# Attention with one 32-row group of TensorE per head, maxima one quad further ahead, batch 0 without the trip through DRAM

## The diff under test

- A head's 32 rows are used alone: `qx` and `kx` hold four heads on four groups of 32 partitions, and every fill and score contracts the 32 rows of its head at `tile_position=(32 * head, 0)`. The head of a fill differs from that of the score ahead of it. The zero-padded copies `qa`, `qb`, `ka`, `kb` are gone, and one load of a quad serves both passes (a ring of 6).
- The maxima run two quads ahead of the scores instead of a batch ahead, 12 fills for 10 score steps of a quad, and go straight into `qx` by a DMA from SBUF to SBUF.
- Batch 0 is projected straight into head rows by widened weights (`wqx`, `wkx`), with no store and reload. The projections of batches 1 to 3 ride inside the body of the batch before.
- Normalising moves from DVE to ACT, and the broadcast adds of bv and bo become a bias of an activation and one two-row matmul. The rows of h2 for DRAM come from POOL, not from a transpose back.
- One block instead of two; loops are unrolled; the constants of the sort are made in the attention, as are the two-part biases of the experts, now two rows instead of 128.

```diff
-    FILLS = [[(0, 3, 0)], [(1, 3, 0)], [(0, 2, 0), (0, 0, 384)], [(1, 2, 0), (1, 0, 384)],
-             [(2, 3, 0)], [(3, 3, 0)], [(2, 2, 0), (2, 0, 384)], [(3, 2, 0), (3, 0, 384)],
-             [(0, 1, 0), (2, 1, 256)], [(1, 1, 0), (3, 1, 256)]]
+    FILLS = [(h, ((3, 0),)) for h in (2, 3, 0, 1)] + [(h, ((2, 0), (0, 384))) for h in (2, 3, 0, 1)] + [
+        (h, ((1, 0),)) for h in (1, 3, 0, 2)]
+    FILL_AT = [(n,) for n in range(8)] + [(8, 9), (10, 11)]
...
-                def rowmax_fill(b, q, f):
...
-                    for head, tile, col in FILLS[f]:
-                        mm = pe.matmul(fill_bank(b, q, f)[:, col:col + P * (tile + 1)], qa[:, q % 2, head, tile * P:(tile + 1) * P],
-                                       ka[:, q % 2, 0:P * (tile + 1)], start=True, stop=True, skip_group_check=True)
+            def fill(g, f):
...
+                head, parts = FILLS[f]
+                at = slice(HEAD * head, HEAD * (head + 1))
+                for n, (tile, col) in enumerate(parts):
+                    mm = pe.matmul(X[:, f % 3, col:col + P * (tile + 1)], qx[at, r, tile * P:(tile + 1) * P], kx[at, r, 0:P * (tile + 1)],
+                                   start=(n == 0), stop=True, tile_position=(HEAD * head, 0), skip_group_check=True)
...
-                        mm = pe.matmul(S[:, BANKS[NU * q + u], col:col + T - P * ch], kb[:, q, ch * P:(ch + 1) * P],
-                                       qb[:, q, head, ch * P:T], start=True, stop=True, skip_group_check=True)
+                return pe.matmul(S[:, (NU * g + u) % 3, col:col + T - P * ch], kx[at, g % RING, ch * P:(ch + 1) * P],
+                                 qx[at, g % RING, ch * P:T], start=(n == 0), stop=True,
+                                 tile_position=(HEAD * head, 0), skip_group_check=True)
...
+            for f in range(NF):
+                fill(0, f)
...
+            for f in range(NF):
+                fill(1, f)
...
+            for g in range(G):
+                for u in range(NU):
+                    scores(g, u)
+                    if g + 2 < G:
+                        for f in FILL_AT[u]:
+                            fill(g + 2, f)
+                    if g > 0 and u % 2 == 1 and u < 9:
+                        values(g - 1, u // 2)
+                    if u >= 8:
+                        scores_second(g, u)
+                    use_of_M(g, u)
...
+            def first_rows(n):
+                q, key = n // 2, n % 2
...
+                pe.matmul(FIRST_BANKS[n % 4], wide[:, P * q:P * (q + 1)], hT[:], start=True, stop=True).then_inc(first_ps, 1)
...
+            def max_rows(g):
+                sp.wait_ge(max_lo, g + 1)
+                for half in range(2):
+                    sp.dma_start(qx[MAX_ROW + half:P:HEAD, g % RING, :].bitcast(F32).rearrange("j (t p) -> j t p", p=P),
+                                 max_out[:, g % 2, half, :].bitcast(F32)).then_inc(max_saved[g % 2], 16)
```

More of the change, by code:

```diff
@@ L73, in build @@
     PLACE = {(h, ch): u * 512 + col for u, parts in enumerate(UNITS) for h, ch, col in parts}
-    NS = NU // 2
     PV_ORDER = [(0, 1), (1, 3), (3, 3), (2, 4)]
[L81 to L89, removed]
+    FILLS = [(h, ((3, 0),)) for h in (2, 3, 0, 1)] + [(h, ((2, 0), (0, 384))) for h in (2, 3, 0, 1)] + [
+        (h, ((1, 0),)) for h in (1, 3, 0, 2)]
+    FILL_AT = [(n,) for n in range(8)] + [(8, 9), (10, 11)]
+    NF = len(FILLS)
+    AFTER = [sum(len(parts) for _, parts in FILLS[:n + 1]) for n in range(NF)]
+    NMAX = AFTER[-1]
+    assert NMAX == 16 and NF % 3 == 0
     CHOICES = 2
@@ new lines, in build @@
+        mbq = sb("mbq", [P, 4])
+        mbk = sb("mbk", [P, 4])
+        half_neg = sb("half_neg", [P, NT])
+        one = sb("one", [P, 1])
+        wqs, wks, wvs, wos = (sb(n, [P, C]) for n in ("wqs", "wks", "wvs", "wos"))
+        gws = sb("gws", [P, E])
+        gate_b_all = sb("gate_b_all", [P, E])
+        gam_all, bet_all, lng_all, lnb_all = (sb(n, [P, C]) for n in ("gam_all", "bet_all", "lng_all", "lnb_all"))
+        sil = sb("sil", [P, 3, B])
+        silu = sb("silu", [P, B])
+        modc = sb("modc", [P, 4, B])
@@ new lines, in build, with early @@
+        two_ones = sb("two_ones", [2, P], F32R)
+        part_no = sb("part_no", [P, 1])
+        def early(at, n):
+            return probs[:, 0, at:at + n]
+        wqx, wkx = early(0, 4 * P), early(4 * P, 4 * P)
+        pieces = [early((8 + 4 * n) * P, T).bitcast(F32R) for n in range(4)]
+        silu_wide = late[:, 0].rearrange("p (b c) -> p b c", b=B)
+        wmods = late[:, 1:3].rearrange("p n t -> p (n t)")[:, 0:6 * C]
+        bias_lo = late[0:2, 3, :].bitcast(F32R)
+        b1_raw, b2_raw = w1s[0:2, 0:E * F], w2s[0:2, 0:E * C + TT * C]
@@ new lines, in build @@
+        order = sb("order", [P, E])
+        euler = sb("euler", [P, NT])
+        later = sb("later", [P, P], BF16)
+        ones = sb("ones", [P, P], BF16)
+        lane = sb("lane", [P, P], BF16)
+        tile_no = sb("tile_no", [P, TILES])
+        steps = sb("steps", [P, NT])
+        goes_on = sb("goes_on", [P, E * NT])
+        spare = sb("spare", [P, TILES])
+        pair_no = sb("pair_no", [P, PAIRS], BF16)
+        top = sb("top", [P, 9, NT])
+        n_tiles, tile_end, tile_start = (sb(n, [P, E]) for n in ("n_tiles", "tile_end", "tile_start"))
@@ new lines, in build, with room, take @@
+        owner_i = sb("owner_i", [1, TILES], I32)
+        take_from = sb("take_from", [P, TILES], I32)
+        put_to = sb("put_to", [P, TILES], I32)
+        x_t = sb("x_t", [P, 2, P])
+        f_stats = sb("f_stats", [P, NT, 6])
+        f_mv = sb("f_mv", [P, NT, 2])
+        f_vare, f_rstd_t, f_shift_t = (sb(n, [P, NT]) for n in ("f_vare", "f_rstd_t", "f_shift_t"))
+        def room(buf):
+            at = 0
+            def take(shape, dt=F32):
+                nonlocal at
+                n = math.prod(shape)
+                words = n if dt in (F32, F32R, I32) else (n + 1) // 2
+                v = buf[:, at:at + words]
+                at += words
+                if dt is not F32:
+                    v = v.bitcast(dt)
+                if len(shape) > 1:
+                    names = "abcd"[:len(shape)]
+                    v = v.rearrange(f"p ({' '.join(names)}) -> p {' '.join(names)}", **dict(zip(names, shape)))
+                return v
+            return take
@@ new lines, in build @@
+        take = room(probs[:].rearrange("p n u -> p (n u)"))
+        pick = take([4, NT, E])
+        sels = take([CHOICES, E, NT])
+        taken = take([E * NT], BF16)
+        before = take([E * NT], BF16)
+        full = take([E, NT])
+        place = take([E, NT])
+        placed = take([CHOICES, E, NT])
+        slots, slot_tile, slot_lane = (take([PAIRS]) for _ in range(3))
+        hot_tile = take([PAIRS, TILES], BF16)
+        hot_value = take([PAIRS, 2, TILES], BF16)
+        passed = take([TILES, E])[0:1]
@@ new lines, in build @@
+        owner = take([TILES])[0:1]
+        back = take([2, TILES])
+        row_of = take([4, TILES])
+        hot_lane = take([PAIRS, P], BF16)
+        xg = take([XG, C])
+        yt = take([YR, C])
+        g_act = take([2, F])
+        g_t = take([2, F])
+        take = room(o_spread[:].rearrange("p q t -> p (q t)"))
+        mix = take([NT, C])
+        take = room(v_pad[:].rearrange("p a t h i -> p (a t h i)"))
+        y_in = take([CHOICES, NT, C])
+        outs = y_in[:, 0]
+        S = ps("S", [P, 3, 512])
@@ new lines, in build, with H1, GT, XT @@
+        X = ps("X", [P, 3, 512])
+        O = ps("O", [P, 512])
+        M = ps("M", [P, 512])
+        FIRST_BANKS = (S[:, 0], S[:, 1], S[:, 2], O[:])
+        LAST_HEADS = (X[:, 0], X[:, 1], X[:, 2], S[:, 0])
+        def H1(j):
+            return X[:, j % 2]
+        def GT(j):
+            return X[:, 2] if j % 2 == 0 else S[:, 0]
+        def XT(j):
+            return (O, M)[j % 2][:, 0:P]
+        def Y(j):
+            return S[:, 1 + j % 2, 0:C]
+        counts, ranks, found = M[:, 0:E], M[:, 128:128 + E * NT], M[:, 256:256 + 2 * TILES]
@@ new lines, in slot @@
+            def slot(g):
+                b, q = g // QUADS, g % QUADS
+                e = b - 1
+                for n in range(NS):
+                    select(g, n)
+                    if g == 1 and n == 3:
+                        gate_sign(0)
+                    if g == 2 and n == 0:
+                        gate_scale(0)
+                    if g == 2 and n == 1:
+                        gate_sign(1)
+                    if g == 2 and n == 4:
+                        gate_scale(1)
+                    if g in (0, 1) and n in (0, 2):
+                        halves(T * (2 * g + n // 2))
+                    if g == 3:
+                        halves(T * (4 + n))
+                        if n == 4:
+                            halves(T * 9)
+                    if g == 4 and n == 0:
+                        halves(T * 10)
+                    if g == 4 and n == 2:
+                        plan()
```

(200 more changed lines are left out.)

2001 lines of the change are left out of this document (879 added, 1122 removed).

## The program it belongs to

```python
x = L0_attn_x                                  # (4, 512, 128)
mod = (_silu(L0_c) @ L0_wmod).reshape(4, 6, 1, -1)
h = _layernorm(x) * (1 + ca) + sa
# attention: 16 heads of width 8, causal
q, k, v = split_heads(h @ Wq + bq), split_heads(h @ Wk + bk), split_heads(h @ Wv + bv)
att = jnp.einsum('bhtd,bhsd->bhts', q, k) * (1.0 / math.sqrt(8))
att = jax.nn.softmax(jnp.where(causal, att, -jnp.inf), axis=-1)
o = jnp.einsum('bhts,bhsd->bhtd', att, v)
x = x + ga * (_layernorm(o @ Wo + bo) * gamma + beta)
h = _layernorm(x) * (1 + cb) + sb
# mixture of experts: top 2 of 8, D=128, F=512, exact GELU, then a layer norm
x = x + gb * moe(h)
```

## The kernel as it stood

| | |
|---|---|
| time before, median of 3 | 452.83 us (452.17 to 454.63) |
| profiled execution | 453.45 us, its span 451.6 us |
| PE matmuls busy | 344.7 us (76%) |
| DVE busy | 254.4 us (56%) |
| ACT busy | 171.1 us (38%) |
| POOL busy | 184.7 us (41%) |
| mean granted TensorE clock | 0.85 of full speed |

### Its profile

One profiled execution on the slowest core, in us unless ns is written; L12 is line 12 of the kernel. 1 busy time (PEld: TensorE's weight loads), 2 busy tenths in 40 slices (PEclk: granted clock), 3 DMA queues, 4 the chain that ended last, 5 costly groups with the idle time before them and its releaser, 6 DMA issues. The chain is left out here.

```text
span 451.6 us, 7797 instructions
## 1 busy us (share of the span) xinstructions
PE 344.7 (76%) x2067; PEld 230.4 (51%) x2067; DVE 254.4 (56%) x965; ACT 171.1 (38%) x329; POOL 184.7 (41%) x234
## 2 busy tenths in 40 slices
PE   1678797997999978999998833139989999997000
PEld 1455564763665446646553522016766777776000
DVE  6528978885887838788414144942323333333472
ACT  1131211774664554545866401103322333331441
POOL 4810522331232222232334213234887777764142
PEclk9958886998998996988998955557999999999555
DMA  3667474446652232121300000001111111120611
GB/s 118 181 191 206 156 222 113 143 147 205 185 176 86 86 87 82 36 80 41 89 0 1 23 1 25 4 17 29 42 33 49 55 49 54 54 48 31 190 47 46
DMA packets 34011, 38.72 MB, mean 86 GB/s; under 512 B 4882, under 2 KB 21136, under 8 KB 33906
## 3 DMA queue, kind: packets, MB, share of 16 engines
q1 hardware_dynamic: 31476, 33.16, 24.5%
q0 software_dynamic: 2496, 5.12, 4.3%
HBM read 25.96 MB, written 12.30 MB: 85 GB/s over the span
## 5 line engine op out<-in xcount | busy, mean ns | idle before, releaser
L867 DVE CUSTOM_DVE_ANT_0 junk<-X,mask 128x384 f32<-128x384 f32 (+3 forms) x240 | 105.7, 487 | 28.1 <-PE X L497 17.9
L749 ACT ACTIVATE probs<-S 128x512 f32<-128x512 f32 x160 | 90.6, 600 | 67.2 <-PE S L527 66.2
L407 POOL TENSOR_SCALAR_AFFINE_SELECT probs<-probs 128x512 f32<-128x512 f32 (+1 forms) x80 | 43.7, 546 | 130.1 <-ACT probs L749 129.9
L527 PE MATMUL S<-qb,kb 128*128 128x512 f32 (+3 forms) x256 | 80.1, 384 | 0.2 <-ACT probs L749 0.2
L497 PE MATMUL X<-ka,qa 128*128 128x384 f32 (+3 forms) x240 | 70.2, 362 | 12.4 <-DVE maxes L867 9.3
L1359 DVE COPY g_t<-GT 128x512 f32<-128x512 f32 x39 | 27.0, 692 | 64.9 <-PE GT L1187 64.7
L527 PEld LDWEIGHTS S<-qb,kb 128*128 128x128 f32 x256 | 44.2, 202 | 34.7 <-ACT probs L749 24.2
L497 PEld LDWEIGHTS X<-ka,qa 128*128 128x128 f32 x240 | 46.9, 213 | 24.2 <-DVE maxes L867 16.0
L541 PE MATMUL O<-probs,v_pad 128*32 128x256 f32 (+3 forms) x512 | 50.8, 475 | 0.0
L1113 POOL DMA_INDIRECT xg<-h_rows,take_from x39 | 37.8, 969 | 26.7 <-DVE put_to L1353 14.3
L1118 POOL DMA_INDIRECT y_rows<-yt,put_to x39 | 38.3, 981 | 20.9 <-DVE yt L1365 13.1
(11 more groups left out here) (197 smaller groups left out, 446.6 us busy)
## 6 DMA issues: line engine op xcount, KB each, us to landing
ka<-k_rows SPq DMA_DIRECT2D x16, 256.0 KB
kb<-k_rows SPq DMA_DIRECT2D x16, 256.0 KB
w_raw<-in_L_ffn_w SPq DMA_DIRECT2D x8, 512.0 KB, 4.7
qb<-q_rows SPq DMA_DIRECT2D x64, 52.0 KB
q_rows<-q_out SPq DMA_DIRECT2D x12, 256.0 KB, 2.9
k_rows<-k_out SPq DMA_DIRECT2D x12, 256.0 KB, 3.7
qa<-q_rows SPq DMA_DIRECT2D x64, 48.0 KB
y_in<-y_rows SPq DMA_DIRECT2D x8, 256.0 KB, 4.5
```

The costliest lines, as they stand in the source:

```text
L407: pool.affine_select(out=v, in_=v, compare_op=ALU.is_ge, fill=0.0, base=0, pattern=pattern, channel_multiplier=-1).then_inc(masked, 1)
L527: mm = pe.matmul(S[:, BANKS[NU * q + u], col:col + T - P * ch], kb[:, q, ch * P:(ch + 1) * P], qb[:, q, head, ch * P:T], start=True, stop= ...
L749: act.activation(probs[:, q % 2, u * 512:(u + 1) * 512], S[:, BANKS[NU * q + u], :], ACT.Exp, scale=SCALE).then_inc(exps, 1)
L867: dve.tensor_tensor_reduce(out=junk[:, (k + n) % 2, 0:width], in0=fill_bank(b, q, f)[:, col:col + width], in1=mask[:, T - width:T], scale= ...
```

## Timing with the edit

The kernel now needs 15.9% more time.

| | before | after |
|---|---|---|
| time, median | 452.84 us (452.17 to 454.63) | 523.94 us (522.85 to 529.61) |
| ratio | 1 | 1.159, 95% interval 1.152 to 1.167 |
| profiled execution | 453.45 us, span 451.6 us | 529.61 us, span 527.8 us |
| mean granted TensorE clock | 0.850 | 0.685 |

The account below looks back on a forecast made before the run. PE bound the old quads, DVE the new at 11 us. Scores ending at 222 instead of 258 us save 36; one block and no transpose back may give 2 or 3, 5 are lost: 419 us predicted, 402 to 442.

Parts of the forecast that it names:

- DVE becomes the limit: Attention quads: with fills and scores side by side, DVE instead of PE sets the pace, 11 us a quad, gaining 1 us.
- relief of PE: Quads carrying both passes: a fill and the score beside it run side by side, taking some 4 us of PE off each.
- the sum: Attention timeline: maxima to 50 us, fourteen quads at 11 us to 204, two with scores alone 17.5 us to 222.
- The start: Before the scores: first fill at 30 us instead of 36.3, then two quads of maxima with projection take 20, to 50.
- The 39 expert tiles keep their work: Experts, after the attention: tail of the last batch, sort and 39 tiles were taken to keep their work.
- 5 us lost: Attention: POOL's added biases, gates and sort constants, and projections and batch ends sharing one PSUM bank, cost 5 us.
- The way to the other side: Attention: no row-group overlap, 2 us a quad for tiling and waits, 42 us more, near 460; slower by over 0.5%: 0.08.
- The 80.1 and 70.2 us of scores and fills: PE time of scores and fills in the kernel before, called most of PE's 133.2 busy us in twelve quads.

## Afterwards

### Why the prediction was wrong

The prediction was 419 us, 402 to 442, with 0.88 on faster; the kernel takes 523.9 us.

**The main cause is the 32-row form of the fills and scores, at whose work TensorE was granted half its clock.** Put alone into the kernel before, it took 524.2 us against 452.2; with the fills and scores of the kernel after back on 128 rows, the time fell from 523.9 to 479.6 us. In the attention the clock was 0.56 where before had 0.92 to 0.93, with PE busy nine tenths of the time, and the same 128-row projection took 1142 ns instead of 644 (with fills and scores on 128 rows). On 128, 64 and 32 rows the kernel before had a clock of 0.93, 0.74 and 0.54 from 100 to 240 us. What in the form lowers the clock stays open: 192 more 128-row products between the 32-row ones left it at 0.50, and changes of form with nearly all work on 128 rows cost some of it too.

**The step that failed: "DVE becomes the limit", at 11 us a quad.** It put the relief of PE at 4 us a quad, for which it showed no row, and took as given the clock of 0.93 that the kernel before had in its middle quads. The overlap it counted on is real: score and fill start within 0.01 us of each other, and at full clock a pair of 512 columns took 0.43 us to the next product, against 0.64 on 128 rows. But at half clock the pair took 0.72 us, and PE's other work, in its old form, took nearly twice its time: eight value products of 384 columns 1.44 us instead of 0.78. The 160 exps took 258.5 us, 16.2 us a quad, where the sum had 171.5; before had 175.9, with four quads of maxima and all projections done ahead. At full clock the step came true in part: from 80 to 92 us of after DVE was busy 10.3 of 12 us and 12 exps began, 10 us a quad; from 148 to 156 us it was 6.4 of 8 us and 6 exps, 13 us a quad.

**The start: right in the sum, not in its terms.** The first fill was put at 30 us and started at 20.4; the two quads of maxima behind it were put at 20 us and took 27. So the scores, put at 50 us, started at 47.5 (before: 76.7), partly by luck.

**"The 39 expert tiles keep their work": wrong, 25 us.** They keep the columns but not the form. The bias products went from 128 rows (126 of them zeros) to 2, and a tile from 2.64 to 3.33 us at full clock; by its four changes of form that is some 0.17 us each, an estimate. With the bias products back on 128 rows a tile took 2.64 us and the kernel 491.0 us.

**"5 us lost" to POOL and to the turns on one bank: too small.** With fills, scores and bias products all back on 128 rows the kernel took 448.3 us in one execution and 457.1 to 458.9 in three, 29 to 40 us above the forecast, although in its trace the exps start 35 us earlier than before's. That kernel also lacks the overlap, so not all of this is POOL. With only fills and scores back on 128 rows a stall of 4.6 us behind POOL's bias halves is in the trace; the rest was not taken apart.

**The way to the other side** was row groups that do not overlap, with 2 us a quad for changes of tiling, and was given 460 us. The first half did not occur, as the pairs overlapped. Changes of form did cost time, but half the clock stood in no term of it either, and the kernel came out 64 us above it.

**A reading.** The 80.1 and 70.2 us of scores and fills that the prediction set beside 133 us of PE in twelve quads are those of all sixteen; three quarters of them, 113 us, are still most of it.

### What to carry to other kernels

Rows of zeros were cheap here: in a kernel whose PE work is otherwise on 128 rows, cutting fills and scores to 32 rows cost 72 us, and cutting a bias product to 2 rows cost 0.69 us a tile, while with the padded ones the clock was 0.92 in the attention and 0.98 in the experts. Before using row groups, look at the granted clock of the stretch and count how often neighbouring products change form; if a kernel on row groups shows a busy PE at clock 0.5, compare an unchanged product's duration in both kernels, and do the one form alone in the old kernel. Filling in with products of another form was no cure: 192 of 128 rows, one ahead of each 32-row fill, took the kernel from 523.9 to 734.5 us.

### What the hardware showed that was not expected

- A PE busy 140 of 140 us stayed at half clock, in before with only the scores on 32 rows and in after with 192 more 128-row products.
- At half clock a score or fill of 512 columns is followed after 0.42 us by one of its own form, and after 0.72 us where its neighbours have another form. 160 products of 32 rows and 8 columns, one ahead of each 128-row fill, cost 73 us, part of it through the clock (0.79 over the span where before had 0.86).
- Half of the change of form was worse than all of it: 598 us with only the scores on 32 rows, 524 us with scores and fills.
